# Three cross-attention layers written anew: a head's maxima in one operation, its exponentials in two halves, and a row transfer inside SBUF

## The chip, the cores and the metric

The program runs on one core of a Trainium2 chip. The metric is the device time of one execution of the whole decoder, in microseconds. PE is the matrix engine (TensorE), DVE the vector engine, ACT the scalar engine, POOL is GpSimd, and SP is the queue engine that issues nearly all DMAs here. Lines such as L722 are lines of the kernel before.

## The reference

The kernel computes a decoder of four layers, each with a self-attention, a cross-attention and a feed-forward part, on x of shape 8 x 256 x 128 (batch, query, model). The change touches three of the four cross-attentions, called L0x, L1x and L3x. Each of them computes, with 16 heads of width 8 and 512 keys from a fixed context:

```
q = layernorm(x) @ Wq ; k = ctx @ Wk ; v = ctx @ Wv          (L1x, L3x: + biases)
scores = einsum('bhqd,bhkd->bhqk', q, k) / sqrt(8)            (L3x: masked keys at -inf)
x = x + (softmax(scores) @ v, heads joined) @ Wo              (L1x, L3x: + bias)
```

## The kernel before

One batch (256 queries, 512 keys) is one pass, and there are eight. A head is only 8 wide, so PE's contraction would be nearly empty. The kernel therefore splits q and k into three bf16 parts each (POOL does it, `split`), stores them to DRAM, and reads them back stacked on top of each other in `q_stack` and `k_stack` (SP, `stack`, one DMA group for four heads). A head's scores are then one bf16 matmul over 125 stacked rows. Three more rows of `q_stack` (125 to 127) hold the negative maximum of each query, also as three bf16 parts, against ones in `k_stack`.

The scores are computed twice:

- *Queries on partitions*, 2 x (128 queries x 512 keys), only to find each query's maximum. PE writes them into `ps_ring` (L968), DVE reduces each of the two halves in an operation of its own (L722; in L3x L719, which adds the mask and takes the maximum). These are the items `s`.
- *Keys on partitions*, 4 x (128 keys x 256 queries), now with the maximum subtracted by the three extra rows. PE writes them into `ps_t` (L998; L1005 adds the mask in L3x), and ACT takes the exponential of all 1024 columns at once into `p_ring` (L861). This is `scores`.

Between the two lies the path of the maxima: after eight heads DVE negates and splits the maxima in five small operations (`negate`, L740 to L749), PE turns them (`m`, L945), DVE copies them out of PSUM (L702), SP stores them to DRAM (L544), waits, and reads them back into rows 125 to 127 (L547).

PE multiplies the exponentials with v for four heads at a time, in two halves (`values_first`, `values_second`, L1038), ACT copies the result (`outputs`, L868), PE turns it back (`norm`, L899, in two items), DVE divides by the sums (L706, L710), PE turns it again (L904), ACT copies (L800), PE projects (`project`, L1065), DVE adds to x (L763; L769 adds the bias in L1x and L3x).

Nothing schedules this: `order_by_slots` writes the order out by hand, in 16 slots, one a head, and every engine goes through the same list in that order. In a slot stand the `scores` of head u of batch b and the two `s` items of head u of batch b+1, and around them the small items at fixed slots. The PSUM buffers: `ps_ring` has three banks of 512 columns and serves every `s` half and all of x, q8, k, v, m, norm and headsT in turn; `ps_t` holds two heads of 1024 columns; `ps_o` is one bank. PE waits for the user three places back in the ring before it writes.

Of the kernel before, what the change touches and what calls it, by code (L numbers as in the profile page):

```python
# [172 lines left out]
def attention(nc, x_sb, const, w, cfg, ahead):  # L173

    H, hd, nkeys = cfg["heads"], cfg["hd"], cfg["nkeys"]
    causal, cross, rope = cfg.get("causal"), cfg.get("cross"), cfg.get("rope")  # L180
    masked, latent = cfg.get("masked"), cfg.get("latent")
    mask_each = cfg.get("mask_each")
    masked = masked or mask_each
    qk_bias, out_bias = cfg.get("qk_bias"), cfg.get("out_bias")
# [1 line left out]
    nqc = H * hd // P
    hpc = P // hd
    nkc = cfg["kchunks"]
    nkt = nkeys // P
    vcols = cfg["vcols"]  # L190
    small = hd < 32
    gh = 4 if small else hpc
    groups = H // gh
    hpu = 1 if nkeys == KX else 2
    units = H // hpu

    if causal:
        pieces = [(0, 0, 0, S), (S, 1, P, P)]
    else:
        pieces = [(S * t, t, 0, S) for t in range(nkt)]  # L200
    hcols = 2 * BANK // hpu
    used = sum(p[3] for p in pieces)
    last_unit = lambda g: ((g + 1) * gh - 1) // hpu
# [3833 lines left out]
```

## Time and profile before

| what | value |
|---|---|
| median of three runs (lowest to highest) | 2796.28 us (2781.83 to 2797.79) |
| the profiled execution's own time | 2793.18 us |
| its span, first to last instruction | 2791.4 us |
| busy: PE, DVE, ACT, POOL | 2337.3, 1611.7, 1335.3, 720.1 us |
| L0x, from its first layer-norm operation to the end of its last addition | 151.5 to 460.1 us |
| L1x, the same | 936.6 to 1248.0 us |
| L3x, the same | 2346.9 to 2692.9 us |

The three layers take 308.6 + 311.4 + 346.0 = 966 of 2791 us. The rest of the program is the same text before and after the change. PE's busy time counts a matmul from its first row to the end of its pipeline, so a busy PE may still have room.

### The profile page before, as it was taken

To read this page: it belongs to the slowest core of one execution; us is meant where nothing else is said; L and a number is where in the kernel's file an instruction comes from. 1 tells how busy PE (TensorE), PEld (TensorE's weight loads), DVE (VectorE), ACT (ScalarE), POOL (GpSimd) and SP (SyncE) were. 2 spreads that over 40 slices of the span, in tenths; PEclk is the share of its full clock that TensorE was granted. 3 is DMA by queue.
4 is the path that set the end of the run, shared out by engine and by line. 5 is a ranking of instruction groups with operands and counts; after the bars stand their busy time and mean duration, and the time that the engine had idled before them with its cause. 6 is when DMAs were issued, how large, how long until landed. Compare 5 with 4: busy or idle time off the path is not lost. (4 is left out here: it accounts for less than half of the span.)

```text
span 2791.4 us, 50125 instructions
## 1 busy us (share of the span) xinstructions
PE 2337.3 (84%) x16595; PEld 1499.5 (54%) x16595; DVE 1611.7 (58%) x5025; ACT 1335.3 (48%) x3199; POOL 720.1 (26%) x994
## 2 busy tenths in 40 slices
PE   6968988878898588862959999887969997899989
PEld 4624444745555244431746666567847774455553
DVE  4757773146666687843126666453457774877730
ACT  3735553125554245546317676432336565355442
POOL 0122210544433322200752332124411112222100
...
GB/s 77 2 71 89 86 73 125 86 64 31 32 31 16 41 90 92 90 23 80 110 83 1 1 1 2 80 119 122 135 52 2 1 2 44 90 80 71 53 18 15
DMA packets 130799, 159.36 MB, mean 57 GB/s; under 512 B 22881, under 2 KB 93035, under 8 KB 129412
## 3 DMA queue, kind: packets, MB, share of 16 engines
...
q10 hardware_dynamic: 2624, 1.32, 0.3%
...
## 5 line engine op out<-in xcount | busy, mean ns | idle before, releaser
L719 DVE CUSTOM_DVE_ANT_0 L3x_ps_ring<-L3x_ps_ring,L3x_mask_q 128x512 f32<-128x512 f32 x256 | 173.7, 707 | 62.1 <-PE L3x_ps_ring L968 48.7
L722 DVE TENSOR_REDUCE L0x_mx<-L0x_ps_ring 128x1 f32<-128x512 f32 x256 | 166.3, 685 | 59.2 <-PE L0x_ps_ring L968 58.4
L861 ACT ACTIVATE L3x_p_ring<-L3x_ps_t 128x1024 f32<-128x1024 f32 x128 | 131.0, 1024 | 140.3 <-PE L3x_ps_t L1005 140.3
L722 DVE TENSOR_REDUCE L1x_mx<-L1x_ps_ring 128x1 f32<-128x512 f32 x256 | 165.6, 685 | 45.5 <-PE L1x_ps_ring L968 44.6
L861 ACT ACTIVATE L1x_p_ring<-L1x_ps_t 128x1024 f32<-128x1024 f32 x128 | 130.3, 1025 | 105.4 <-PE L1x_ps_t L998 104.5
L861 ACT ACTIVATE L0x_p_ring<-L0x_ps_t 128x1024 f32<-128x1024 f32 x128 | 130.5, 1025 | 94.8 <-PE L0x_ps_t L998 94.2
L1381 ACT ACTIVATE L2a_probs<-L2a_ps_s,L2a_top 128x256 f32<-128x256 f32 x256 | 117.8, 472 | 79.2 <-DVE L2a_top L1331 79.2
L998 PE MATMUL L3x_ps_t<-L3x_q_stack,L3x_k_stack 128*128 128x256 bf16 x512 | 120.1, 275 | 5.5 <-ACT L3x_p_ring L861 5.4
L1381 ACT ACTIVATE L3a_probs<-L3a_ps_s,L3a_top 128x128 f32<-128x128 f32 (+1 forms) x256 | 104.0, 422 | 38.4 <-DVE L3a_top L1327 36.3
L1005 PE MATMUL L3x_ps_t<-L3x_mask_k,const_ident_bf 128*128 128x256 bf16 x512 | 119.4, 274 | 0.0
L968 PE MATMUL L0x_ps_ring<-L0x_k_stack,L0x_q_stack 125*128 125x512 bf16 x256 | 98.3, 409 | 23.4 <-DVE L0x_mx L722 17.1
L968 PE MATMUL L1x_ps_ring<-L1x_k_stack,L1x_q_stack 125*128 125x512 bf16 x256 | 97.4, 404 | 23.1 <-DVE L1x_mx L722 17.1
L968 PE MATMUL L3x_ps_ring<-L3x_k_stack,L3x_q_stack 125*128 125x512 bf16 x256 | 96.5, 406 | 13.2 <-DVE L3x_mx L719 9.2
L1265 POOL COPY L3a_wide<-L3a_inverse 128x128 f32<-128x128 f32 x128 | 33.8, 293 | 225.4 <-DVE L3a_inverse L1344 225.4
L1327 DVE CUSTOM_DVE_ANT_0 L3a_ps_s<-L3a_ps_s,const_causal_min 128x128 f32<-128x128 f32 (+1 forms) x256 | 83.8, 389 | 12.0 <-PE L3a_ps_s L1460 11.9
L1331 DVE TENSOR_REDUCE L2a_top<-L2a_ps_s 128x2 f32<-128x512 f32 x128 | 81.9, 681 | 12.5 <-PE L2a_ps_s L1460 12.5
L1761 PE MATMUL L1a_ps_p<-const_max_rows,const_ones_bf 128*128 128x512 bf16 x265 | 76.1, 397 | 13.8 <-DVE L1a_w_cs L3265 13.8
L998 PE MATMUL L0x_ps_t<-L0x_q_stack,L0x_k_stack 128*128 128x256 bf16 x512 | 78.6, 277 | 5.6 <-ACT L0x_p_ring L861 5.6
L998 PE MATMUL L1x_ps_t<-L1x_q_stack,L1x_k_stack 128*128 128x256 bf16 x512 | 77.9, 276 | 5.6 <-ACT L1x_p_ring L861 5.6
L1349 DVE TENSOR_TENSOR L2a_oT<-L2a_ps_o,L2a_spread 128x256 f32<-128x256 f32 x64 | 27.1, 423 | 95.9 <-ACT L2a_spread L1398 83.6
L2290 DVE TENSOR_TENSOR L2f_hid<-L2f_gated,L2f_ps 128x256 f32<-128x256 f32 (+1 forms) x93 | 38.8, 420 | 74.2 <-ACT L2f_gated L2351 74.1
L1038 PE MATMUL L1x_ps_o<-L1x_p_ring,L1x_v 128*32 128x256 f32 x1024 | 69.5, 390 | 10.4 <-ACT L1x_p_ring L861 6.6
...
## 6 DMA issues: line engine op xcount, KB each, us to landing
...
L0f_w<-L0f_in_w SPq DMA_DIRECT2D x32, 256.0 KB, 7.5
...
L1f_w<-L1f_in_w SPq DMA_DIRECT2D x32, 256.0 KB, 3.1
kept_x<-ctxT SPq DMA_DIRECT2D x24, 256.0 KB, 3.2
```

The lines of the kernel that those rows point to most:

```text
L719: dve.tensor_tensor_reduce(bank, bank, mask_q[:, qt, :], 1.0, 2 * MASKED, ALU.add, ALU.max, accum_out=mx[:, qt, h:h + 1]).then_inc(took_se ...
L722: dve.tensor_reduce(mx[:, qt, h:h + 1], bank, AX, ALU.max).then_inc(took_sem(n), 1)
L861: act.activation(pr, pt, ACT.Exp, scale=scale).then_inc(exp_done.sem, 1)
L968: last = pe.matmul(out, queries[:, t * P:(t + 1) * P], keys[:, 0:seen_keys], start=True, stop=small or not masked)
L998: last = pe.matmul(out, keys[:, t * P:(t + 1) * P], queries[:, q0:q0 + nq], start=True, stop=small and not masked)
L1005: last = pe.matmul(out, const["ident_bf"][:], mask_k[:, par if mask_each else 0, t, q0:q0 + nq], start=False, stop=True)
L1038: last = pe.matmul(outputs(g, par)[rows, 0, q0:q0 + nq], val, prob, start=(i == 0), stop=(i == len(pieces) - 1), skip_group_check=True)
L1327: last = dve.tensor_tensor_reduce(span, span, const["causal_min"][:, S - keys_of(t):S], 1.0, -2 * MASKED, ALU.add, ALU.min, accum_out=top[ ...
L1331: dve.tensor_reduce(top[:, slot, j, :], bank.rearrange("p (t k) -> p t k", t=QT), AX, ALU.min).then_inc(top_done, 1)
L1381: last = act.activation(probs[:, n % P_RING, t, 0:keys_of(t)], ps_s[:, n % s_banks, S * t:S * t + keys_of(t)], ACT.Exp, scale=-1.0, bias=t ...
L1761: pe.matmul(bank, const["ones_bf"][:], wide, start=True, stop=True)
L2290: dve.tensor_tensor(hid[0:rows, n % 2, i, :], gated[0:rows, m % H_RING, :], h_bank(m)[0:rows, TILE:2 * TILE], ALU.mult).then_inc(h_out, 1)
```

## The change

`attention` becomes `attention_cross`, which serves only these three layers. It computes the same. What is different:

- **Maxima.** PE writes both halves of a head's scores into one slot of `ps_s` (two slots of two banks), and DVE reduces both in one operation over 1024 columns. In L3x it stays at two operations of 512.
- **Exponentials.** `ps_t` is now three banks of 512 columns. A head is two items `t` (u, 0) and (u, 1), each two matmuls (four with the mask), and each has an exponential of 512 columns. The small items x, q, k, m and turned take their turn in the same three banks; v, norm and y take theirs in `ps_s`.
- **The path of the maxima.** `negate` is four operations, ACT copies the turned maxima, and SP moves them with three DMAs from the SBUF tile `m_rows` into the three rows of `q_stack`; the tensor in DRAM is gone.
- **Small work.** `norm` is one item of eight transposes with one reciprocal; the addition to x is one operation of 256 columns; the bias of the output is added by POOL, early.
- **Order.** A slot is: t (u, 0), phase 1, t (u, 1), phase 2, s, phase 3, with head s of one batch beside head (s - 13) mod 16 of the batch before or the same. The layers are written out without a loop (L0x and L1x had one). Counters of semaphores start at zero and need no first increment.

The places of the small items, in slots from a batch's first `s`:

```diff
-            after_scores = {0: [("negate", 1, 0)], 1: [("ln", 0, 2)], 3: [("outputs", 3, -1)], 7: [("outputs", 0, 0)],
-                            8: [("negate", 0, 1)], 12: [("outputs", 1, 0)], 15: [("outputs", 2, 0)]}
...
+    for kind, k, time, phase in (("ln", 0, -19, 1), ("ln_rest", 0, -18, 1), ("x", 0, -16, 3), ("q", 0, -14, 2), ("k", 0, -13, 2),
+                                 ("split", 0, -13, 3), ("stack", 0, -7, 3), ("stack", 1, -6, 3), ("stack", 2, -5, 3),
+                                 ("stack", 3, -3, 3), ("v", 0, 3, 3), ("negate", 0, 7, 3), ("m", 0, 9, 3),
+                                 ("negate", 1, 15, 3), ("m", 1, 17, 3)):
+        put(kind, k, time, phase)
+    for g in range(GROUPS):
+        ends = LAG + GH * g + GH - 1
+        put("values_first", g, ends + 2, 3)
+        put("values_second", g, ends + 3, 2)
+        put("outputs", g, ends + 4, 1)
+    put("norm", 0, LAG + 22, 2)
+    put("turned", 0, LAG + 25, 1)
+    put("y", 0, LAG + 26, 2)
+
+    both = []
+    for s in range(H):
+        u, off = (s - LAG) % H, 1 if s >= LAG else 0
+        both.append(("t", (u, 0), off))
+        both += places.get((s, 1), [])
+        both.append(("t", (u, 1), off))
+        both += places.get((s, 2), [])
+        both.append(("s", s, 1))
+        both += places.get((s, 3), [])
```

The buffers, and what PE waits for before it writes into one:

```diff
-        ps_ring = ps("ps_ring", [P, banks, BANK])
-        ps_t = ps("ps_t", [P, 2, 2 * BANK])
-        ps_o = ps("ps_o", [P, 4 - banks, 2, S])
+        ps_s = ps("ps_s", [P, S_SLOTS, 2, BANK])
+        ps_t = ps("ps_t", [P, T_BANKS, BANK])
+        ps_o = ps("ps_o", [P, 2, S])
...
+                    if o in t_place and t_place[o] >= T_BANKS:
+                        wait_out(pe, t_users[t_place[o] - T_BANKS])
+                    if o in s_place and s_place[o] >= S_SLOTS:
+                        wait_out(pe, s_users[s_place[o] - S_SLOTS])
```

Maxima, exponentials and the path between them (T_BANKS is 3, S_SLOTS 2, HALF 8):

```diff
-                                dve.tensor_reduce(mx[:, qt, h:h + 1], bank, AX, ALU.max).then_inc(took_sem(n), 1)
+                            last = dve.tensor_reduce(mx[:, :, k], s_bank(o), AX, ALU.max)
...
-                        act.activation(pr, pt, ACT.Exp, scale=scale).then_inc(exp_done.sem, 1)
+                        act.activation(p_ring[:, u % RING, j * BANK:(j + 1) * BANK], t_bank(o), ACT.Exp, scale=scale).then_inc(out["t"].sem, 1)
...
-                            dve.tensor_copy(m_rows[:, a, 0 if small else par, :], bank.bitcast(BF16)[:, 0:S]).then_inc(took_sem(n), 1)
+                        act.activation(m_rows[:, k], t_bank(o).bitcast(BF16)[:, 0:S], ACT.Copy).then_inc(out["m"].sem, 1)
...
-                        sp.dma_start(m_dram[half].rearrange("i h k -> (i h) k"), m_rows[0:3 * H, half, 0]).then_inc(
-                            m_stored[half].sem, 16)
-                        wait_step(sp, m_stored[half], b, 16)
-                        sp.dma_start(q_stack[MAX_ROW:MAX_ROW + 3, par, heads], m_dram[half][:, heads]).then_inc(
-                            m_stacked[half].sem, 16)
+                        for i in range(3):
+                            sp.dma_start(q_stack[MAX_ROW + i:MAX_ROW + i + 1, par, heads],
+                                         m_rows[H * i + HALF * k:H * i + HALF * (k + 1), k]).then_inc(m_stacked[k].sem, 16)
```

PE's order in L0x, before, from the item k of one batch to the second `norm` item; the rows L968 are halves of a head's maxima pass:

```order
L925 MATMUL L0x_ps_ring<-kept_x 128x512
L968 MATMUL L0x_ps_ring<-L0x_k_stack,L0x_q_stack 128x512
L1038 MATMUL L0x_ps_o<-L0x_p_ring,L0x_v 32x256 x8
L998 MATMUL L0x_ps_t<-L0x_q_stack,L0x_k_stack 128x256 x4
L968 MATMUL L0x_ps_ring<-L0x_k_stack,L0x_q_stack 128x512
L1038 MATMUL L0x_ps_o<-L0x_p_ring,L0x_v 32x256 x8
L899 MATMUL L0x_ps_ring<-const_ident,L0x_oT 128x128 x4
L968 MATMUL L0x_ps_ring<-L0x_k_stack,L0x_q_stack 128x512
L998 MATMUL L0x_ps_t<-L0x_q_stack,L0x_k_stack 128x256 x4
L968 MATMUL L0x_ps_ring<-L0x_k_stack,L0x_q_stack 128x512
L899 MATMUL L0x_ps_ring<-const_ident,L0x_oT 128x128 x4
```

And now, from item q in slot 2 to slot 4 (L601 is the maxima pass, L620 the two `t` items, L634 values, L643 norm, L591 v):

```order
L582 MATMUL L0x_ps_t<-L0x_xT,kept_x 128x256
L601 MATMUL L0x_ps_s<-L0x_k_stack,L0x_q_stack 128x512 x2
L634 MATMUL L0x_ps_o<-L0x_p_ring,L0x_v 32x256 x8
L620 MATMUL L0x_ps_t<-L0x_q_stack,L0x_k_stack 128x256 x4
L587 MATMUL L0x_ps_t<-kept_x 128x512
L634 MATMUL L0x_ps_o<-L0x_p_ring,L0x_v 32x256 x8
L643 MATMUL L0x_ps_s<-const_ident,L0x_oT 128x128 x8
L601 MATMUL L0x_ps_s<-L0x_k_stack,L0x_q_stack 128x512 x2
L591 MATMUL L0x_ps_s<-kept_x 128x128 x4
L620 MATMUL L0x_ps_t<-L0x_q_stack,L0x_k_stack 128x256 x4
```

What moved: k, the second values half, norm and v all stand in slot 3 now, with one maxima pass between norm and v, where two-and-a-half slots held them with a half pass between nearly every two.

DVE's order in L0x now, in slots 3 to 9 (L441 is the reduction of a head, L473 and L477 the division, L487 the addition to x, L451 to L458 `negate`):

```order
L473 RECIPROCAL L0x_inverse<-L0x_ps_s 128x32
L477 TENSOR_TENSOR L0x_heads_out<-L0x_ps_s,L0x_inverse 128x128 x2
L441 TENSOR_REDUCE L0x_mx<-L0x_ps_s 128x2 x4
L487 TENSOR_TENSOR x_sb<-x_sb,L0x_ps_s 128x256
L441 TENSOR_REDUCE L0x_mx<-L0x_ps_s 128x2
L451 TENSOR_SCALAR L0x_mparts<-L0x_mx 128x2x8
L453 SCALAR_TENSOR_TENSOR L0x_mparts<-L0x_mx,L0x_mparts 128x2x8
L455 SCALAR_TENSOR_TENSOR L0x_mrest<-L0x_mx,L0x_mparts 128x2x8
L458 TENSOR_TENSOR L0x_mparts<-L0x_mrest,L0x_mparts 128x2x8
L441 TENSOR_REDUCE L0x_mx<-L0x_ps_s 128x2 x5
```

What moved: whole heads stand between the small pieces, the copy of the turned maxima is gone from DVE, and so is one of the five `negate` operations.

SP's order in L3x before, around the first eight heads' maxima (L544, L547) and the stacks of the next batch (L559, L564):

```order
L538 DMA L3x_k_dram<-L3x_k_parts 128x3x512
L544 DMA L3x_m_dram<-L3x_m_rows 48x256
L547 DMA L3x_q_stack<-L3x_m_dram 3x2048
L559 DMA L3x_q_stack<-L3x_q_dram 24x1024 x3
L564 DMA L3x_k_stack<-L3x_k_dram 24x2048 x3
```

And now:

```order
L341 DMA L3x_k_dram<-L3x_k_parts 128x3x512
L358 DMA L3x_q_stack<-L3x_q_dram 24x1024 x3
L363 DMA L3x_k_stack<-L3x_k_dram 24x2048 x3
L347 DMA L3x_q_stack<-L3x_m_rows 1x8x256 x3
L358 DMA L3x_q_stack<-L3x_q_dram 24x1024 x3
```

What moved: the first group of stacks of the next batch now stands ahead of the row transfer, which is three DMAs of eight pieces each, with no wait between them.

## Rows read from the trace of the kernel before

**Rows 1.** The page's costliest group: busy, mean ns of one, idle before it.

```profile
L719 DVE CUSTOM_DVE_ANT_0 L3x_ps_ring<-L3x_ps_ring,L3x_mask_q 128x512 f32<-128x512 f32 x256 | 173.7, 707 | 62.1 <-PE L3x_ps_ring L968 48.7
```

**Rows 2.** Copies of the turned heads, one a batch: first and last start show the period.

```profile
L800 ACT ACTIVATE L0x_headsT<-L0x_ps_ring x2: 392/392/392, 287.3 to 319.7; 128x256 f32<-128x256 f32 x2
...
L800 ACT ACTIVATE L1x_headsT<-L1x_ps_ring x2: 392/392/392, 1070.1 to 1103.1; 128x256 f32<-128x256 f32 x2
...
L800 ACT ACTIVATE L3x_headsT<-L3x_ps_ring x2: 392/392/392, 2492.1 to 2529.5; 128x256 f32<-128x256 f32 x2
```

**Rows 3.** Busy time of the engines over three batches each of L0x and L3x.

```profile
core 0: us, PE busy (x) PEld busy (x) DVE busy (x) ACT busy (x) POOL busy (x), PEclk, DMA share, GB/s
269.30:366.50 97.20, 87.40 (x772) 46.79 (x769) 75.41 (x175) 57.30 (x76) 22.86 (x27) 1.00 0.31 92
...
2472.40:2584.50 112.10, 104.79 (x963) 66.30 (x960) 85.28 (x291) 57.24 (x72) 22.87 (x27) 1.00 0.25 75
```

**Rows 4.** Timeline of PE in one batch of L0x: start, time, line, tiles, count.

```profile
307.64 1.16 PE L939 MATMUL L0x_ps_ring<-kept_x 128*128 128x128 f32 x8
308.64 0.60 PE L998 MATMUL L0x_ps_t<-L0x_q_stack,L0x_k_stack 128*128 128x256 bf16 x4
309.08 0.38 PE L968 MATMUL L0x_ps_ring<-L0x_k_stack,L0x_q_stack 125*128 125x512 bf16 x1
309.30 0.60 PE L915 MATMUL L0x_ps_ring<-L0x_xT,kept_x 128*128 128x256 f32 x2
309.73 0.38 PE L968 MATMUL L0x_ps_ring<-L0x_k_stack,L0x_q_stack 125*128 125x512 bf16 x1
...
310.84 1.12 PE L925 MATMUL L0x_ps_ring<-kept_x 128*128 128x512 f32 x2
311.80 0.38 PE L968 MATMUL L0x_ps_ring<-L0x_k_stack,L0x_q_stack 125*128 125x512 bf16 x1
312.11 1.07 PE L1038 MATMUL L0x_ps_o<-L0x_p_ring,L0x_v 128*32 128x256 f32 x16
313.11 0.61 PE L998 MATMUL L0x_ps_t<-L0x_q_stack,L0x_k_stack 128*128 128x256 bf16 x4
```

**Rows 5.** Timeline of DVE in the same batch.

```profile
300.70 0.17 DVE L740 TENSOR_SCALAR L0x_mparts<-L0x_mx 128x16 bf16<-128x16 f32 x1
...
301.76 1.29 DVE L722 TENSOR_REDUCE L0x_mx<-L0x_ps_ring 128x1 f32<-128x512 f32 x2
302.97 0.48 DVE L627 BATCH_NORM_STATS2 L0x_stats<-x_sb 128x6 f32 x2
...
303.86 1.29 DVE L722 TENSOR_REDUCE L0x_mx<-L0x_ps_ring 128x1 f32<-128x512 f32 x2
305.07 0.59 DVE L640 TENSOR_SCALAR L0x_xn<-x_sb,L0x_mean_var,L0x_rstd 128x128 f32 x2
...
315.95 0.29 DVE L710 TENSOR_TENSOR L0x_heads_out<-L0x_ps_ring,L0x_inverse 128x128 f32<-128x128 f32 x1
```

**Rows 6.** Timeline of ACT in the same batch.

```profile
300.86 1.94 ACT L861 ACTIVATE L0x_p_ring<-L0x_ps_t 128x1024 f32<-128x1024 f32 x2 [0.51 <-PE L0x_ps_t L998]
...
308.92 0.60 ACT L844 ACTIVATE L0x_v<-L0x_ps_ring 128x512 f32<-128x512 f32 x1 [0.94 <-PE L0x_ps_ring L939]
```

**Rows 7.** PE's write of a head's scores, and the exponential that waited for it.

```profile
296.43 0.61 PE L998 MATMUL L0x_ps_t<-L0x_q_stack,L0x_k_stack 128*128 128x256 bf16 x4
...
297.08 1.02 ACT L861 ACTIVATE L0x_p_ring<-L0x_ps_t 128x1024 f32<-128x1024 f32 x1 [0.79 <-PE L0x_ps_t L998]
```

**Rows 8.** SP's wait in L0x for the first hop: in total, times, longest.

```profile
SPq L547 <- DMA L0x_m_dram<-L0x_m_rows: 22.1, 16, 3.3
```

**Rows 9.** Start of the exponentials of L0x, and the last addition of the layer.

```profile
L861 ACT ACTIVATE L0x_p_ring<-L0x_ps_t x128: 1018/1023/1045, 200.7 to 450.8; 128x1024 f32<-128x1024 f32 x128
...
L763 DVE TENSOR_TENSOR x_sb<-x_sb,L0x_ps_o x2: 279/284/289, 459.6 to 459.8; 128x128 f32<-128x128 f32 x2
```

**Rows 10.** The page's DMA issues: KB each, median us from issue to landing.

```profile
L0f_w<-L0f_in_w SPq DMA_DIRECT2D x32, 256.0 KB, 7.5
```

More of the change, by code:

```diff
@@ L170, in plan_fidelity, with attention_cross, put @@
         a.take("tail_" + n, shape, loaded=False)
[L173 to L184, printed above, removed]
-    scale = cfg["scale"]
[L186 to L203, printed above, removed]
+def attention_cross(nc, x_sb, const, w, cfg, ahead):
+    H, HD, KT = 16, 8, KX // P
+    qk_bias, out_bias, masked = cfg.get("qk_bias"), cfg.get("out_bias"), cfg.get("masked")
+    scale = cfg["scale"]
+    GH = 4
+    GROUPS = H // GH
+    HALF = H // 2
+    T_BANKS, S_SLOTS = 3, 2
+    places = {}
+    def put(kind, k, time, phase):
+        places.setdefault((time % H, phase), []).append((kind, k, 1 - time // H))
+    for kind, k, time, phase in (("ln", 0, -19, 1), ("ln_rest", 0, -18, 1), ("x", 0, -16, 3), ("q", 0, -14, 2), ("k", 0, -13, 2),
[20 more added lines that the diff above has]
+        both += places.get((s, 3), [])
+    order = [(kind, k, seq + off) for seq in range(-3, B + 3) for kind, k, off in both if 0 <= seq + off < B]
+    t_users = [o for o in order if o[0] in ("t", "x", "q", "k", "m", "turned")]
+    s_users = [o for o in order if o[0] in ("s", "v", "norm", "y")]
+    t_place = {o: n for n, o in enumerate(t_users)}
+    s_place = {o: n for n, o in enumerate(s_users)}
+    assert len(order) == len(set(order))
@@ L312, in attention @@
-        later = {"m": 2, "norm": 3, "headsT": 3}
-        if small:
-            later["v"] = 4
-        stage = [0 if n < early else later.get(it[0], 1) for n, it in enumerate(items)]
-        full = [sem.step(f"full_{st}_", max(1, stage.count(st))) for st in range(5)]
-        took = {(who, st): sem.step(f"{who}_took_{st}_", max(1, sum(i[2] == who and stage[n] == st for n, i in enumerate(items))))
-                for who in ("act", "dve") for st in range(5)}
-        def item(kind, which=0):
-            return [n for n, i in enumerate(items) if i[0] == kind][which]
@@ L324, in made @@
-        def made(eng, b, n):
-            wait_step(eng, full[stage[n]], b, sum(stage[m] == stage[n] for m in range(n + 1)))
-        def taken(eng, b, n):
-            key = (items[n][2], stage[n])
-            wait_step(eng, took[key], b, sum((items[m][2], stage[m]) == key for m in range(n + 1)))
-        def took_sem(n):
-            return took[items[n][2], stage[n]].sem
-        src_loaded = sem.step("src_loaded", 16)
-        ln_done = sem.step("ln_done", 3 * QT + 1)
-        ln_pool = sem.step("ln_pool", 1)
```

924 lines of the change are left out of this document (283 added, 641 removed).

## The prediction

> **What bounds the kernel now.** I read the period of a batch first. The copies of the turned heads come once a batch: 319.7 - 287.3 = 32.4 us in L0x, 33.0 in L1x, 37.4 in L3x [rows 2]. Eight batches of that, with a start and an end, are the 966 us of the three layers. The busy times over three such periods come next [rows 3]: in L0x PE has 87.4 of 97.2 us, DVE 75.4, ACT 57.3; in L3x PE 104.8 of 112.1. So no engine but PE is near its limit, at full clock (PEclk 1.00), and the question is what PE's 32.4 us consist of.
>
> The timeline of PE answers that [rows 4]. When nothing holds it, the next group starts before the last one's pipeline is empty, so I take start to start: the four `scores` matmuls 0.44 us, half a maxima pass 0.22, v 1.00, q 0.43, k 0.96, and a half of the values 1.00, plus 0.09 to get into one (a maxima half is followed by values after 0.31 instead of 0.22). One batch of L0x is then 16 x 0.44 + 32 x 0.22 + 8 x 1.09 + (1.00 + 0.43 + 0.96) = 7.0 + 7.0 + 8.7 + 2.4 = 25.1 us, plus the small transposes (x, m, norm, turned) and the projection, some 18 matmul steps of 0.11 = 2.0: **27.1 us**. The mask of L3x adds 64 steps of 0.11 = 7.0: 34.1 us. PE therefore loses 5.3 us a batch in L0x, 5.9 in L1x and 3.3 in L3x, to waits for DVE and ACT and to the empty pipelines behind them. Nothing in the change makes PE's own work less; these losses are all that it can win, plus something at the two ends of a layer.
>
> **The change, part by part.**
>
> *One reduction for a head.* Two reductions of 512 queued behind each other take 1.29 us from the first start to the last end, and 1.21 (302.97 - 301.76) until the next operation starts [rows 5]; the second costs 0.60, of which 512 columns can be at most that. Three take 2.01 at worst. The trace has no reduction of 1024 columns. Its bounds are 1.29 (no better than the pair) and 1.07 (if all fixed time fell away: 0.60 less some 0.07 for each half). I take 1.13 queued and 1.22 where DVE waited, since one fixed part of about 0.1 goes. That saves 16 x 0.08 = 1.3 us of DVE a batch. In L3x the operation stays (707 ns each [rows 1]), so nothing.
>
> *The small work of DVE.* `negate` took 1.06 us from its first operation to the next reduction [rows 5]; with four operations, two of them independent, 0.75. The copy of the turned maxima leaves (2 x 0.28). The layer norm's pieces stay at 0.89 and 0.6. The division takes three operations of about 0.29 instead of four. All of this lies on DVE, which has slack on average: it counts only through PE's waits below.
>
> *Halved exponentials.* Two of 1024 columns queued behind each other take 1.94 us, so the second adds 0.92; a copy of 512 columns takes 0.60 [rows 6]. A queued half then takes 0.60 - 0.10 = 0.50 and an isolated one 0.60. ACT's batch grows by 32 x 0.50 - 16 x 0.92 = 1.3 us at best and 32 x 0.60 - 16 x 1.02 = 2.9 at worst, plus 2 x 0.38 for the maxima's copies: from 19.1 to 21 to 23 us, under PE's 27. It is a cost where PE runs through short slots. Its gain is that a bank comes free after 0.6 instead of 1.02 us.
>
> *PE's waits in the new order.* I walked one batch of L0x slot by slot with these durations, 0.17 us for PE's pipeline to empty and 0.05 for a handoff (PE ends at 297.04, the exponential starts at 297.08 [rows 7]). A slot without values is 0.88 us of PE, less than DVE's 1.13 and ACT's 1.0; one with values is 1.97. The order pairs them two by two, so PE runs into the other two after each second short slot:
> - slots 7 to 10: the addition, `negate` 0 and four reductions meet. DVE ends head 7's `negate` 2.2 us after PE's s7, m waits for it, and s10 waits for s8's reduction until 3.45 us. PE loses 1.1.
> - slots 12 to 14: the layer norm (0.89) before s13. PE loses 0.5.
> - slots 0 to 2: ACT has four halves, an output, x and m, 3.4 us, against 2.1 of PE. PE loses 1.0.
> - slot 3: norm stands in one of the two slots of `ps_s`, and v, two places on, must wait until DVE has divided: three operations of 0.29, 0.6 of it in sight.
> - slots 4 to 6: exponentials behind v, an output and the turned heads. PE loses 0.9.
>
> Together 4.1 us, period 27.1 + 4.1 = **31.2** against 32.4. In L1x ACT has no v: 3.9, **31.0** against 33.0. In L3x each slot of PE is 0.44 longer, the reductions are 1.3 a slot against 1.32, and of the five only slot 3 and a bit of ACT remain, 1.0: **35.1** against 37.4. The gains are 1.2 + 2.0 + 2.3 = 5.5 us a batch, over seven periods 38.5 us.
>
> *The path of the maxima.* The first hop, to DRAM and back, made SP wait 22.1 us in 16 times, 1.4 each, 3.3 at the longest [rows 8]. It stood between slots 10 and 16, with 12 us of room, so taking it out is worth nothing by itself; it is what lets t start 13 slots after s. In the new order from m (slot 9) to t (0, 0) (slot 13) are 5.4 us. The chain: PE 0.3, ACT behind its exponentials 0.8, the copy 0.4, three issues 1.1, landing 1.4: 4.0. It fits; with the 3.3 it is 5.9 and costs 0.5. The three DMAs go out without a wait, so I count one landing. The Trainium skill speaks against such splitting: "DMA: Bandwidth & Descriptors", in "Rules for kernel authors", says to coalesce many small transfers, since under 64 KB one pays mostly overhead. What it would make here is a rival below.
>
> *The ends of a layer.* From the first exponential to the end of the last addition L0x takes 200.7 to 460.1 us, and the last exponential starts at 450.8, so 8.3 us follow its end [rows 9]. With one norm item, one division and one addition in that chain I get 6.7, and the last heads' exponentials follow each other in halves through three banks, some 3 us less. The first exponential needs thirteen heads' maxima instead of sixteen, but is held by the k split and its stack, ahead of which no row transfer may go: 0 to 4 us, I take 2.5. Sum 7 a layer, 21 us. POOL's bias (16 additions) and the missing loop cost nothing: POOL has 23 of 97 us [rows 3].
>
> **Sum.** 2793.2 (the profiled execution) - 38.5 - 21 = 2733.7; the median stands 3.1 above it: **2737 us**, 2.1% faster.
>
> **Rivals.**
> - *Packed.* My walk finds waits that the buffers absorb, and PE runs at 27.1, 27.1 and 34.1. For it: each new wait is some tenths wide. Gains 5.3 + 5.9 + 3.3 = 14.5 x 7 + 21 = 122: 2674 us.
> - *The waits are traded.* ACT's halves come isolated (0.60 each, 2.9 us more a batch) and slot 3 and the short slots cost twice what I walked, 8 us; L0x and L1x stay where they are and L3x wins a little. Against it: ACT has 40 of 97 us free [rows 3]. Only the ends remain: about 2775 us.
> - *The rows come one after another.* Three landings of 1.4 instead of one: 4.0 + 2.8 = 6.8 against 5.4, 1.4 us more in each of 24 batches, 34 us: 2771. The Trainium skill, "DMA: Bandwidth & Descriptors" ("Anatomy of one DMA"), puts about 2.0 us fixed on each; by that, an estimate, the chain would be 8.6 us and the batch 3.2 longer.
> - *Slower: the rows come late.* They are queued right behind the first stack group of the next batch. If they land as slowly as the slowest group of the profile's page, 7.5 us [rows 10], the chain is 10.1, PE stands 4.7 us at t (0, 0) in each of 24 batches, 113 us: 2850. From a landing of 5.3 us on the kernel is slower than before, from 6.4 on by over 1%. Against it: the 3.3 us at the longest.
>
> **How the numbers follow.** Chances: the forecast 0.50, packed 0.17, traded 0.20, in turn 0.07, late 0.06. The two cases on the fast side and the forecast's own spread (a wait of 2 to 6 us for my 4) give 2674 to 2775; leaving out half of "packed" and all of "late", the range is 2685 to 2790 us. One per cent, 28 us, is about what a measurement of this kernel can tell from no change. Faster by that (under 2768): the forecast, packed and a fifth of the others, 0.74. Within it: 0.20. Slower: 0.06.
>
> **What would show it.** The period from the copies of the turned heads (31.2, 31.0, 35.1); a reduction of 1024 columns at 1.13 to 1.22 us; exponentials of 0.60 with every second queued; PE idle before v for DVE's division, before m and s10 for DVE, and before the second t in slots 1 and 2 for ACT; no wait of PE's for `m_rows`' DMAs. The prediction is wrong if PE waits for a DMA at t (0, 0), if the reduction costs 1.3 or more, or if the waits of a batch sum to under 2 or over 6 us.

## The result

The changed kernel takes 2728.5 us in the median of 8 runs (2726.0 to 2734.1), the kernel before 2795.1 us in the runs beside them: ratio 0.977, 95% interval [0.975, 0.979]. It is 2.3% faster. The profiled execution has a span of 2724.3 us against 2791.4.

I compare the traces by cutting each layer at the first exponential, at the first exponential of its last batch, and at the first work of the next layer (us, from the starts of these instructions):

| | L0x | L1x | L3x | sum of the change |
|---|---|---|---|---|
| start, up to the first exponential | 49.2 → 44.1 | 49.5 → 42.7 | 52.0 → 45.5 | -18.4 |
| seven batches | 228.3 → 213.9 | 228.6 → 212.1 | 257.9 → 241.6 | -47.2 |
| last batch and what follows | 31.8 → 31.8 | 34.0 → 32.2 | 37.1 → 36.0 | -2.9 |

That is 68.5 us; the rest of the program takes 1.4 us more. A second trace of the changed kernel has 1.6 us less in the three starts together and 1.0 us less in the bodies, so a microsecond or two between two traces means nothing.

First the steady batches. The copies of the turned heads, three in each row (against [rows 2]):

```profile
L558 ACT ACTIVATE L0x_headsT<-L0x_ps_t x3: 458/458/458, 273.1 to 335.6; 128x256 f32<-128x256 f32 x3
...
L558 ACT ACTIVATE L1x_headsT<-L1x_ps_t x3: 445/445/445, 1036.4 to 1098.3; 128x256 f32<-128x256 f32 x3
...
L558 ACT ACTIVATE L3x_headsT<-L3x_ps_t x3: 378/378/378, 2436.4 to 2506.5; 128x256 f32<-128x256 f32 x3
```

Two periods each: 31.3, 31.0 and 35.1 us. The busy times over three periods of L0x and of L3x, against [rows 3]:

```profile
261.00:354.80 93.80, 88.90 (x770) 43.51 (x769) 67.69 (x108) 60.29 (x130) 22.99 (x27) 1.00 0.32 92
2423.80:2529.10 105.30, 103.68 (x963) 65.28 (x962) 78.21 (x267) 61.46 (x127) 24.90 (x30) 1.00 0.28 81
```

PE does the same matmuls in 93.8 us instead of 97.2. DVE has 8 us less to do in three batches of L0x, and ACT 3 us more. Groups of the profile's page, the first against [rows 1]:

```profile
L438 DVE CUSTOM_DVE_ANT_0 L3x_ps_s<-L3x_ps_s,L3x_mask_q 128x512 f32<-128x512 f32 x256 | 169.9, 718 | 38.3 <-PE L3x_ps_s L601 37.2
...
L441 DVE TENSOR_REDUCE L0x_mx<-L0x_ps_s 128x2 f32<-128x1024 f32 x128 | 152.2, 1220 | 40.4 <-PE L0x_ps_s L601 39.4
L542 ACT ACTIVATE L0x_p_ring<-L0x_ps_t 128x512 f32<-128x512 f32 x256 | 140.7, 622 | 66.0 <-PE L0x_ps_t L620 66.0
```

A reduction of 1024 columns takes 1.22 us, a halved exponential 0.62. What they cost queued stands in the timeline of DVE for slots 7 to 9 of one batch, and PE beside it:

```profile
308.15 0.42 DVE L487 TENSOR_TENSOR x_sb<-x_sb,L0x_ps_s 128x256 f32<-128x256 f32 x1 [1.96 <-PE L0x_ps_s L656]
308.58 1.23 DVE L441 TENSOR_REDUCE L0x_mx<-L0x_ps_s 128x2 f32<-128x1024 f32 x1
309.84 0.17 DVE L451 TENSOR_SCALAR L0x_mparts<-L0x_mx 128x16 bf16<-128x16 f32 x1
...
310.34 0.17 DVE L458 TENSOR_TENSOR L0x_mparts<-L0x_mrest,L0x_mparts 128x16 bf16<-128x16 f32 x1
310.44 3.48 DVE L441 TENSOR_REDUCE L0x_mx<-L0x_ps_s 128x2 f32<-128x1024 f32 x3
```

```profile
309.25 0.60 PE L620 MATMUL L0x_ps_t<-L0x_q_stack,L0x_k_stack 128*128 128x256 bf16 x4
309.86 0.61 PE L601 MATMUL L0x_ps_s<-L0x_k_stack,L0x_q_stack 125*128 125x512 bf16 x2
310.66 0.27 PE L608 MATMUL L0x_ps_t<-const_ident_bf,L0x_mparts 128*128 128x128 bf16 x2 [0.19 <-ACT L0x_p_ring L542]
310.77 0.82 PE L620 MATMUL L0x_ps_t<-L0x_q_stack,L0x_k_stack 128*128 128x256 bf16 x4
311.71 0.60 PE L601 MATMUL L0x_ps_s<-L0x_k_stack,L0x_q_stack 125*128 125x512 bf16 x2
312.25 1.07 PE L634 MATMUL L0x_ps_o<-L0x_p_ring,L0x_v 128*32 128x256 f32 x16
```

Three reductions in 3.48 us are 1.13 for a queued one; `negate` takes 0.60 us to the next reduction. PE's steps at their own pace would be 2.85 us from 308.38 to the values of slot 10, which came at 312.25, so 1.02 us are lost. PE stood 0.19 us of it before m, for a bank that ACT had to free. The rest goes by DVE: s9 (309.86) and s10 (311.71) each start just behind the end of the reduction that frees their slot.

The start of a layer is where much of the rest came from, and where something is left. SP at the first batches of L0x, and the first t of the layer:

```profile
187.62 0.36 SPq L341 DMA_DIRECT2D L0x_k_dram<-L0x_k_parts  x1
188.09 1.59 SPq L358 DMA_DIRECT2D L0x_q_stack<-L0x_q_dram  x3
190.30 1.10 SPq L363 DMA_DIRECT2D L0x_k_stack<-L0x_k_dram  x3
191.45 2.18 SPq L347 DMA_DIRECT2D L0x_q_stack<-L0x_m_rows  x3
```

```profile
194.90 1.01 PE L620 MATMUL L0x_ps_t<-L0x_q_stack,L0x_k_stack 128*128 128x256 bf16 x4 [3.74 <-DMA L0x_q_stack<-L0x_m_rows]
```

The rows were copied at 187.1 and go out at 191.45, behind the next batch's first stack group. PE waits 3.74 us for them (4.7 in L1x, 2.4 in L3x) at the first batch of the layer; in no later batch does it wait for them. In the steady batch above m's rows are copied from 310.99 to 311.42 and issued here, the last 2.7 us before the t that needs them (slot 13, at 316.11):

```profile
311.44 2.01 SPq L347 DMA_DIRECT2D L0x_q_stack<-L0x_m_rows  x3
313.56 1.22 SPq L358 DMA_DIRECT2D L0x_q_stack<-L0x_q_dram  x3
```

The exponentials of L0x and its last addition, against [rows 9]:

```profile
L542 ACT ACTIVATE L0x_p_ring<-L0x_ps_t x256: 592/618/686, 195.5 to 433.1; 128x512 f32<-128x512 f32 x128
...
440.12 0.42 DVE L487 TENSOR_TENSOR x_sb<-x_sb,L0x_ps_s 128x256 f32<-128x256 f32 x1 [1.84 <-PE L0x_ps_s L656]
```

From the end of the last exponential (433.7) to the end of the addition are 6.8 us, before 8.3. But from the first to the last exponential of the last batch are 23.7, 23.7 and 27.6 us, before 21.7, 23.8 and 26.2. The 23.8 of L1x before holds a stretch at the lower clock (granted clock 0.93 over that batch); in the run "before, copy by ACT", at 1.00, it is 22.3.

### The profile page after: what moved, and what is told of

It is laid out like the page before. It is cut to its first block and busy times, and to the rows that moved or that the text cites. A ratio compares the mean times of both kernels' runs of the same rounds, so it can differ in the third digit from the quotient of the medians.

```text
span 2724.3 us, 48587 instructions
## 1 busy us (share of the span) xinstructions
PE 2319.3 (85%) x16595; PEld 1478.3 (54%) x16595; DVE 1547.0 (57%) x4593; ACT 1363.3 (50%) x3631; POOL 729.0 (27%) x1007
## 5 line engine op out<-in xcount | busy, mean ns | idle before, releaser
L542 ACT ACTIVATE L3x_p_ring<-L3x_ps_t 128x512 f32<-128x512 f32 x256 | 142.1, 598 | 115.8 <-PE L3x_ps_t L622 115.0
L438 DVE CUSTOM_DVE_ANT_0 L3x_ps_s<-L3x_ps_s,L3x_mask_q 128x512 f32<-128x512 f32 x256 | 169.9, 718 | 38.3 <-PE L3x_ps_s L601 37.2
L542 ACT ACTIVATE L1x_p_ring<-L1x_ps_t 128x512 f32<-128x512 f32 x256 | 140.6, 621 | 89.3 <-PE L1x_ps_t L620 89.3
L441 DVE TENSOR_REDUCE L0x_mx<-L0x_ps_s 128x2 f32<-128x1024 f32 x128 | 152.2, 1220 | 40.4 <-PE L0x_ps_s L601 39.4
L542 ACT ACTIVATE L0x_p_ring<-L0x_ps_t 128x512 f32<-128x512 f32 x256 | 140.7, 622 | 66.0 <-PE L0x_ps_t L620 66.0
L441 DVE TENSOR_REDUCE L1x_mx<-L1x_ps_s 128x2 f32<-128x1024 f32 x128 | 152.1, 1220 | 30.6 <-PE L1x_ps_s L601 29.4
L620 PE MATMUL L3x_ps_t<-L3x_q_stack,L3x_k_stack 128*128 128x256 bf16 x512 | 121.4, 276 | 2.7 <-DMA L3x_q_stack<-L3x_m_rows 2.4
L620 PE MATMUL L0x_ps_t<-L0x_q_stack,L0x_k_stack 128*128 128x256 bf16 x512 | 85.6, 276 | 9.1 <-DMA L0x_q_stack<-L0x_m_rows 3.7
L620 PE MATMUL L1x_ps_t<-L1x_q_stack,L1x_k_stack 128*128 128x256 bf16 x512 | 85.0, 277 | 9.7 <-DMA L1x_q_stack<-L1x_m_rows 4.7
L601 PE MATMUL L0x_ps_s<-L0x_k_stack,L0x_q_stack 125*128 125x512 bf16 x256 | 80.7, 399 | 11.4 <-DMA L0x_k_stack<-L0x_k_dram 6.3
L601 PE MATMUL L3x_ps_s<-L3x_k_stack,L3x_q_stack 125*128 125x512 bf16 x256 | 81.2, 400 | 9.9 <-DMA L3x_k_stack<-L3x_k_dram 5.7
L601 PE MATMUL L1x_ps_s<-L1x_k_stack,L1x_q_stack 125*128 125x512 bf16 x256 | 80.0, 395 | 11.0 <-DMA L1x_k_stack<-L1x_k_dram 6.3
L1044 PE MATMUL L2a_ps_s<-L2a_kT,L2a_qT 64*128 64x256 f32 x512 | 73.6, 406 | 4.0 <-ACT L2a_probs L965 4.0
```

What stands on the lines that cost most here:

```text
L438: last = dve.tensor_tensor_reduce(span, span, mask_q[:, t, :], 1.0, 2 * MASKED, ALU.add, ALU.max, accum_out=mx[:, t, k:k + 1])
L441: last = dve.tensor_reduce(mx[:, :, k], s_bank(o), AX, ALU.max)
L542: act.activation(p_ring[:, u % RING, j * BANK:(j + 1) * BANK], t_bank(o), ACT.Exp, scale=scale).then_inc(out["t"].sem, 1)
L601: last = pe.matmul(s_bank(o)[:, t, :], q_stack[0:MAX_ROW, par, k, t * P:(t + 1) * P], k_stack[0:MAX_ROW, par, k, :], start=True, stop=True)
L620: last = pe.matmul(dst, k_stack[:, par, u, kt * P:(kt + 1) * P], q_stack[:, par, u, :], start=True, stop=not masked)
L1044: last = pe.matmul(ps_s[:, n % s_banks, S * t:S * t + keys_of(t)], qT[rows, par, c, t * P:(t + 1) * P], kT[rows, par, cfg["kchunk"](c), 0: ...
```

## The experiments

The ratios are to the kernel before on the same chip. Two chips were used, so ratios are to be compared, not microseconds. The periods are those between the copies of the turned heads in the middle of a layer.

| run | us | ratio to before | periods L0x, L1x, L3x |
|---|---|---|---|
| changed kernel, again | 2730.0 | 0.9766 [0.9751, 0.9782] | 31.3, 31.0, 35.1 |
| order alone | 2774.5 | 0.9910 [0.9895, 0.9925] | 33.1, 32.9 to 34.7, 36.5 to 38.1 |
| two reductions | 2734.9 | 0.9772 [0.9759, 0.9786] | 31.5, 31.3, 35.1 |
| copy by DVE | 2763.0 | 0.9869 [0.9854, 0.9884] | 32.7 to 34.3, 32.4, 36.5 |
| rows by DRAM | 2733.5 | 0.9761 [0.9747, 0.9776] | 31.3, 31.0, 35.1 |
| v at 4 | 2729.6 | 0.9760 [0.9747, 0.9773] | 31.1, 30.9, 35.1 |
| small places moved | 2730.3 | 0.9755 [0.9738, 0.9772] | 31.1, 30.8, 35.0 |
| rows first | 2723.2 | 0.9734 [0.9721, 0.9747] | 31.3, 31.0, 35.1 |
| before, copy by ACT | 2796.0 | 0.9992 [0.9983, 1.0002] | 32.5, 33.0, 37.4 |
| copy by DVE, later | 2731.0 | 0.9776 [0.9762, 0.9789] | 31.4, 31.1, 35.1 |
| rows, v, ln, m | 2716.8 | 0.9729 [0.9716, 0.9743] | 31.0, 30.7, 35.1 |
| the same, k at 8 | 2716.0 | 0.9714 [0.9700, 0.9727] | 30.3 to 31.3, 30.1, 35.0 |

**The order alone.** Three edits are undone together: two reductions for a head in L0x and L1x, the copy by DVE, and the rows through DRAM (all as in the diffs below). All the rest of the change stays: the order, and also its PSUM slots, the halved exponentials, `negate` in four operations, one `norm` item, one addition and the bias on POOL. "The order" below means all of these together; no run takes the order apart from them.

> The changed kernel with only its new order, its three and two PSUM slots and its halved exponentials left: in L0x and L1x a head's maxima come again from two reductions of 512 columns, the turned maxima are copied by VectorE, and the rows go to a DRAM tensor and back. Theory (the order carries the gain): where DVE is the late one (slots 8 to 10) three more reductions cost 0.1 us each and the copy 0.3, so 0.6 us a batch in L0x and L1x and 0.3 in L3x, 12 us; the hop adds 1.4 us to each of three first exponentials, 4 us: some 2744 us, 0.982 of the kernel before. Rival (the three edits beside the order carry it): DVE gets back 1.3 us of reductions and 0.56 us of copies a batch, and if PE waits for all of it, 16 x 1.9 + 8 x 0.6 = 35 us, and the hop 1.4 us in 24 batches another 34: 2797 us, no gain left (1.00).

Measured 0.991: neither the theory's 0.982 nor the rival's 1.00. Against the changed kernel it is 1.4% or 40 us slower, two and a half times the 16 us that I gave the three edits. Its L0x period, 33.1 us, is longer than before the change. Its seven batches take 230.2, 228.9 and 251.1 us (before 228.3, 228.6, 257.9), its starts 45.2, 44.6 and 45.4. So the order with what stays beside it shortens the starts by 15.5 us and the body of L3x by 7, and the bodies of L0x and L1x not at all.

The trace also shows why its periods are uneven. The rows now come late: PE waits for them in five batches of L1x after the first, 0.3 to 0.65 us each, and once 1.4 us in L3x:

```profile
2462.87 0.27 PE L623 MATMUL L3x_ps_t<-L3x_q_stack,L3x_k_stack 128*128 128x256 bf16 x1 [1.41 <-DMA L3x_q_stack<-L3x_m_dram]
```

And in one later batch of L0x and two of L1x the granted clock is 0.95, which costs some 1.6 us each (see the copy by DVE below).

**Two reductions.**

```diff
-last = dve.tensor_reduce(mx[:, :, k], s_bank(o), AX, ALU.max)
+for t in range(QT):
+    last = dve.tensor_reduce(mx[:, t, k:k + 1], s_bank(o)[:, t, :], AX, ALU.max)
```

> The changed kernel with one edit undone: two reductions of 512 columns for a head in L0x and L1x (1.29 us a pair, 1.21 queued) in place of one of 1024 (1.22, 1.14 queued). Theory (DVE is late in one or two places of a batch only): three to four reductions of a batch stand in PE's way, 0.07 to 0.1 us each, so 0.3 us in 16 batches, 5 us: 2733 us, 0.978 of the kernel before. Rival (DVE sets the period everywhere): 16 x 0.08 = 1.3 us a batch, 21 us: 2749 us, 0.984.

Measured 0.9772, the changed kernel 0.9766: the intervals do not tell them apart. The periods in L0x and L1x are 0.2 to 0.3 us longer, as the theory had it.

**Copy by DVE.**

```diff
+                    if kind == "m":
...
+                        dve.tensor_copy(m_rows[:, k], t_bank(o).bitcast(BF16)[:, 0:S]).then_inc(out["m"].sem, 1)
...
-                        act.activation(m_rows[:, k], t_bank(o).bitcast(BF16)[:, 0:S], ACT.Copy).then_inc(out["m"].sem, 1)
```

> The changed kernel with one edit undone: VectorE copies the turned maxima, in the same two places of the order. Theory: at slot 9 DVE is already late, the copy stands behind the reduction of head 9 and adds 0.3 us to the wait of slot 10 in 24 batches, while at slot 1 ACT loses 0.38 us of work in a place where PE waits for ACT, which gives up to 0.3 back: 0 to 7 us more, some 2732 us, 0.978 of before. Rival (it is DVE's relief that the whole change lives on): 0.56 us in 24 batches and the chain longer, 13 us or more: 2742 us or more. Rival (ACT is what the order has too much of): 9 us faster, 2719 us.

Measured 0.9869, 28 us slower than the changed kernel. The theory was wrong, and the 13 us of the rival (the gain is DVE's relief) were far too few. PE shows the place, in slots 1 and 2:

```profile
300.69 0.60 PE L601 MATMUL L0x_ps_s<-L0x_k_stack,L0x_q_stack 125*128 125x512 bf16 x2
301.12 0.28 PE L608 MATMUL L0x_ps_t<-const_ident_bf,L0x_mparts 128*128 128x128 bf16 x2
301.24 0.87 PE L620 MATMUL L0x_ps_t<-L0x_q_stack,L0x_k_stack 128*128 128x256 bf16 x4
303.40 0.70 PE L582 MATMUL L0x_ps_t<-L0x_xT,kept_x 128*128 128x256 f32 x2 [1.29 <-DVE L0x_m_rows L463]
```

```profile
300.08 0.17 DVE L451 TENSOR_SCALAR L0x_mparts<-L0x_mx 128x16 bf16<-128x16 f32 x1
...
300.79 2.36 DVE L441 TENSOR_REDUCE L0x_mx<-L0x_ps_s 128x2 f32<-128x1024 f32 x2
303.07 0.28 DVE L463 COPY L0x_m_rows<-L0x_ps_t 128x256 bf16<-128x256 bf16 x1
```

q is the third user of `ps_t` after m, so it needs m's bank. m is written at 301.12, but DVE, which is behind with `negate` 1 and the reductions of s0 and s1, copies it at 303.07. Such a wait stands six times in each layer, 1.2 to 1.6 us long, 23.2 us in all, and it is most of the 1.4 us by which the periods grew.

Two periods of L0x are longer still, 34.3 us, with the same waits. In both the clock granted to PE fell for a stretch, right behind q's wait, to the lower of its two levels (1.2 GHz for 2.4). Here are two periods side by side, then q of the second one and the maxima pass behind it, which takes 1.06 us where those above take 0.60:

```profile
300.49:333.17 32.68, 29.73 (x257) 14.50 (x258) 22.97 (x39) 19.85 (x42) 7.66 (x9) 1.00 0.31 88
333.17:367.50 34.33, 31.38 (x257) 14.91 (x258) 22.98 (x39) 19.87 (x42) 7.66 (x9) 0.95 0.29 84
```

```profile
336.08 1.12 PE L582 MATMUL L0x_ps_t<-L0x_xT,kept_x 128*128 128x256 f32 x2 [1.30 <-DVE L0x_m_rows L463]
337.00 1.06 PE L601 MATMUL L0x_ps_s<-L0x_k_stack,L0x_q_stack 125*128 125x512 bf16 x2
```

That is 1.65 us lost to the clock, and 1.6 in the period that follows. The waits and the clock together are 26.5 of the 28 us. Behind most of q's waits the clock did not fall; in the changed kernel, which has none of these waits, every steady batch has 1.00.

**Rows by DRAM.**

```diff
...
-for i in range(3):
-    sp.dma_start(q_stack[MAX_ROW + i:MAX_ROW + i + 1, par, heads],
-                 m_rows[H * i + HALF * k:H * i + HALF * (k + 1), k]).then_inc(m_stacked[k].sem, 16)
+sp.dma_start(m_dram[k].rearrange("i h k -> (i h) k"), m_rows[0:3 * H, k]).then_inc(m_stored[k].sem, 16)
+wait_tally(sp, m_stored[k], b, 16)
+sp.dma_start(q_stack[MAX_ROW:MAX_ROW + 3, par, heads], m_dram[k][:, heads]).then_inc(m_stacked[k].sem, 16)
```

> The changed kernel with one edit undone: the rows of the maxima go to a DRAM tensor in one DMA, SP waits, and come back in one DMA. Theory (between m and the first t of a half are 5.4 us, and the chain of 4.0 gets 1.4 longer, less the two issues saved): nothing in a steady batch, 1.4 us at each layer's first exponential: 4 us more, 2732 us, 0.978 of before. Rival (the order can only have its lag of 13 slots without the hop): 1.4 us or more in each of 24 batches, 34 us: 2762 us or more, 0.988.

Measured 0.9761: no difference, and the steady periods are the same to the tenth. The theory holds there. From the first issue to the end of the last are 1.6 us with the hop (the store, the wait for it, the load) and 2.0 us with three transfers, so fewer issues pay the hop back. The three starts together are 134.6 us, against 132.3 and 130.7 in the two traces of the changed kernel; 4 us more were expected.

**v at 4.** One number: `("v", 0, 3, 3)` becomes `("v", 0, 4, 3)`.

> The changed kernel with v issued one slot later (time 4 in place of 3), so that norm, s3 and s4 stand between norm's slot of ps_s and its next use by v. Theory (v waits for DVE's division, 0.54 us idle and 0.69 us start to start in every batch): the wait goes, and v's 1.0 us of PE in a short slot lets ACT catch up: 0.7 us in 24 batches, 17 us faster than the changed kernel: some 2712 us, 0.971 of before; the periods 30.6, 30.3 and 34.4. Rival (the wait moves on): ACT sets slots 4 to 6 from its own start, and in L3x nothing else waits: 0 to 5 us, 2725 us, 0.976.

Measured 0.9760, with periods 0.1 to 0.2 us shorter in L0x and L1x and the same in L3x. That is the rival: the wait moves on. PE still waits before v, now for the reduction of s3 in place of the division:

```profile
302.05 1.16 PE L591 MATMUL L0x_ps_s<-kept_x 128*128 128x128 f32 x8 [0.53 <-DVE L0x_mx L441]
```

**Small places moved.** `("ln", 0, -21, 1)`, `("x", 0, -17, 3)`, `("m", 1, 18, 3)`.

> The changed kernel with three small places moved: the layer norm's statistics at time -21 in place of -19 (slot 11, where PE is longer than DVE, in place of 13), x at -17 (slot 15) and the second half's m at 18 (slot 2) in place of -16 and 17. Theory (each cluster's loss is the small work inside it): slots 12 to 14 lose 0.4 us less, slots 0 to 2 0.4 to 0.8 us less of 0.93: 1.0 us in the 16 batches of L0x and L1x, 0.3 in L3x, 18 us faster than the changed kernel: some 2710 us, 0.970. Rival (m has no room): between m at slot 2 and the first t of heads 8 to 15 at slot 5 are some 4.9 us against the chain of 4.0; if q, now ahead of m on ACT, and the issues make it 5.5, PE waits 0.6 us in 24 batches and the gain is half: 2724 us, 0.975.

Measured 0.9755: again no difference beyond the intervals, with periods 0.1 to 0.2 us shorter. The rival's wait for the rows is not there in steady batches, so neither account holds: the losses did not add up as I had them. At the start of a layer x now stands ahead of the first scores and waits there up to 7.5 us for DVE.

**Rows first.** `("m", 0, 9, 3)` stands ahead of `("stack", 0, -7, 3)` in the table.

> The changed kernel with SP's order at slot 9 turned round: the three row transfers of the first half ahead of the first stack group of the next batch. Theory (at the start of a layer SP holds the rows back, with a stack group that waits for the next batch's k store and takes 3.3 us to issue, while PE stands 3.7, 4.7 and 2.4 us at the first t): that wait goes, 2 to 3 us a layer, 8 us: some 2720 us, 0.974 of before, steady periods as they are. Rival (the stacks are what is late at the start, so the next batch's scores wait instead): nothing, 2728 us, 0.977; and if the delayed stack makes PE wait for s0 in every batch, 0.5 us in 24: 2740 us.

Measured 0.9734, against 0.9766 of the changed kernel: 9 us. The theory holds: the starts are 41.7, 39.7 and 42.2 us, 8.7 less in all, the periods unchanged. PE's wait for the rows at the first t is gone in L1x and L3x, and in L0x it is down from 3.74:

```profile
194.84 1.01 PE L620 MATMUL L0x_ps_t<-L0x_q_stack,L0x_k_stack 128*128 128x256 bf16 x4 [1.24 <-DMA L0x_q_stack<-L0x_m_rows]
```

**Before, copy by ACT.** The kernel before with the `m` items given to "act" in place of "dve".

> The kernel before with one part of the change alone: ScalarE copies the turned maxima, nothing else moved. Theory (the copy matters where a buffer waits for it: in the new order q's bank does, in the old one no instruction of PE is recorded as waiting for it): no difference, 1.000 of before, 2797 us. Rival (VectorE's 0.56 us a batch are on the path in any order, as undoing it in the new order cost 28 us): 13 to 28 us faster, 0.990 to 0.995. Rival (ACT's whole exponentials of 1.02 us now delay the copy and with it the rows): up to 0.5 us a batch slower, 1.004.

Measured 0.9992 [0.9983, 1.0002], as the theory had it. The edit that is worth 28 us in one order is worth 5 us at the most in the other, and nothing that shows.

**The changed kernel again.**

> The changed kernel once more, unaltered, on the chip and beside the runs of the three that follow: every theory expects 0.977 of before, as its first runs gave (0.9752 to 0.9786). It is the measure for the small differences of the others.

Measured 0.9766.

**Copy by DVE, later.** The copy by DVE, and `("m", 1, 17, 3)` becomes `("m", 1, 18, 3)`.

> The changed kernel with the turned maxima copied by VectorE, as before in an experiment that cost 28 us, but the second half's m one slot later (time 18 in place of 17). Theory (the cost was the place: q, three users of ps_t behind m, stood 1.29 us for the bank while DVE had two reductions and negate ahead of the copy; at slot 2 q is ahead of m, PE has 1.97 us in slots 2 and 3 and DVE catches up): most of the 28 us come back, the periods fall from 32.7, 32.4 and 36.5 to within 0.4 of the changed kernel's 31.3, 31.0 and 35.1: 2736 us, 0.979. Rival (DVE's 0.28 us twice a batch and the longer chain cost it anywhere): 2755 us or more, 0.986.

Measured 0.9776 against 0.9766: the 28 us come back, and what is left lies inside the intervals. That shows the theory: the place cost them, not the engine. q is now ahead of m:

```profile
294.06 0.70 PE L582 MATMUL L0x_ps_t<-L0x_xT,kept_x 128*128 128x256 f32 x2
294.60 0.60 PE L601 MATMUL L0x_ps_s<-L0x_k_stack,L0x_q_stack 125*128 125x512 bf16 x2
295.03 0.28 PE L608 MATMUL L0x_ps_t<-const_ident_bf,L0x_mparts 128*128 128x128 bf16 x2
```

```profile
296.55 0.28 DVE L463 COPY L0x_m_rows<-L0x_ps_t 128x256 bf16<-128x256 bf16 x1
```

DVE copies 1.5 us after PE wrote, late again. But k, the next user of that bank, has values and two `t` items ahead of it, and starts only 0.2 us late (296.88).

**Rows first, v at 4, statistics at -21, m at 18.**

> The changed kernel with SP's order at slot 9 turned round (rows before the first stack group), v at time 4, the statistics at -21 and the second half's m at 18; x stays at -16, since at -17 it stood ahead of the first scores of a layer and cost 2.8 us there. Theory (each of these small gains stands by itself): 5 to 10 us from the rows, 3 from v, 3 to 6 from the two others: 2714 us, 0.970 of before, periods 30.8, 30.6 and 35.0. Rival (a wait taken out of one place is waited out in the next, whatever is moved): the rows' gain alone, 2722 us, 0.9735.

Measured 0.9729, hardly below the 0.9734 of the rows alone. That is what the rival expected, though the periods of L0x and L1x are 0.3 us shorter.

**The same with k at 8.**

```diff
...
-("k", 0, -13, 2), ("split", 0, -13, 3), ("stack", 0, -7, 3), ("stack", 1, -6, 3), ("stack", 2, -5, 3), ("stack", 3, -3, 3)
+("k", 0, -8, 2), ("split", 0, -7, 3), ("stack", 0, -5, 3), ("stack", 1, -4, 3), ("stack", 2, -3, 3), ("stack", 3, -2, 3)
```

> The kernel with rows first, v at 4, the statistics at -21 and m at 18, and in addition k at time -8 in place of -13 (slot 8 in place of 3), with split at -7 and the stack groups at -5, -4, -3 and -2. Theory (a short slot loses because PE's 0.88 us are less than DVE's 1.2, so k's 0.96 us of PE belong into one: slot 8, where four reductions and negate queue): up to 0.9 of the 1.0 us lost at slots 8 to 10 in 24 batches less what slot 3 had covered, 12 to 20 us less: 2698 us, 0.964. Rival (as with v, the wait moves to s9 or to slot 4): 0.2 us in 24 batches, 5 us: 2710 us, 0.968. Rival (the keys' split now ends at slot 10 or 11 and the first stack group lands just before s0): PE stands 1 us or more for k_stack in each batch, 2740 us or more.

Measured 0.9714, short of the theory's 0.964 and of the first rival's 0.968. The period of L1x falls to 30.1, 0.6 below the run before it; that of L3x does not. In L0x part of the gain is spent again on what the last rival named, the first stack group that lands just behind s0. PE waits for it 0.6 to 1.5 us in five batches of L0x after the first s, and 1.7 us once in L1x:

```profile
319.28 0.59 PE L601 MATMUL L0x_ps_s<-L0x_k_stack,L0x_q_stack 125*128 125x512 bf16 x2 [0.63 <-DMA L0x_k_stack<-L0x_k_dram]
```

It is the fastest kernel of this study, 0.5% below the changed one, but its interval overlaps that of the run without k's move.

## Why the prediction came close, and where it missed

The forecast was 2737 us, the result 2728.5. Step by step:

- *PE's floor and the walk through the slots:* right. Periods 31.3, 31.0 and 35.1 against 31.2, 31.0 and 35.1. In the batch of L0x shown above, the losses are 1.02 us at slots 7 to 10 (1.1 forecast), 0.42 at 12 to 14 (0.5), 0.93 at 0 to 2 (1.0), 0.69 at slot 3 for DVE's division (0.6) and 0.86 at 4 to 6 (0.9). Together they are 3.9 us, for 4.1.
- *Durations:* right for the reduction (1.13 us queued and 1.22 alone) and the exponential (0.49 queued, 0.62 on average); `negate` takes 0.60 for my 0.75. ACT's work for a batch of L0x was priced too high: it went from 19.1 to 20.1 us, and I had 21 to 23.
- *Seven equal periods:* this term was too small. The body shrank by 47.2 us, not 38.5. The first period of a layer (from the first exponential of one batch to that of the next) is 27.6, 27.5 and 32.5 us, before 35.3, 32.3 and 35.0: some 15 us less, where three steady periods give 5.4. The stretch behind the first exponential of L0x, after and before:

```profile
195.50:261.00 65.50, 62.93 (x527) 30.30 (x526) 48.40 (x77) 44.60 (x95) 15.29 (x18) 0.98 0.38 107
```

```profile
200.70:267.00 66.30, 57.45 (x463) 29.73 (x462) 49.86 (x111) 36.70 (x47) 15.26 (x18) 0.92 0.35 86
```

  PE gets 527 matmuls done for 463 and is granted 0.98 of its clock for 0.92. The first period alone, after and before:

```profile
195.52:223.10 27.58, 27.02 (x213) 12.82 (x212) 19.53 (x26) 19.61 (x42) 6.92 (x8) 0.95 0.41 112
```

```profile
200.74:236.05 35.31, 29.27 (x212) 14.73 (x213) 26.12 (x55) 18.69 (x24) 7.64 (x9) 0.85 0.44 97
```

  Outside its busy time PE has 0.6 us there for 6.0. In all three layers it is 1.2 us for 14.5, that is 13.3 less, where three steady periods give 5.8 less. The longest of the waits that are gone was for a group of `k_stack`, 2.4 us in L0x. A stretch at half clock can cost half its length: by the granted clocks that is up to 7.5 us before and 5.2 after. Taken so both times, the clock is some 2.3 of the 9.7 us (15.1 less 5.4) and the idle time the rest; this is an estimate from the traces, and no run holds the clock fixed.
- *The ends of a layer:* the sum was right and its parts wrong. I gave the starts 7.5 us and the ends 13.5; the starts gave 18.4 and the last batches with what follows 2.9. The tail after the last exponential shrank as worked out (6.8 for 6.7 us). "The last heads' exponentials follow each other in halves through three banks, some 3 us less" failed: they take 2.0, 1.4 and 1.4 us more than before, if L1x is taken at full clock (in the two traces compared above it is 0, for the low clock of the one before). ACT is idle 0.46 us for PE ahead of one of the last (432.35), so it is not short of banks there; what sets PE's pace at the end was not tried. The start gained 4.2 to 6.2 us from the first reduction to the first exponential, of which I had allowed 2.5; that thirteen heads' maxima suffice instead of sixteen fits this, but no run moves that number alone.
- *The path of the maxima:* "taking it out is worth nothing by itself" is shown for this order with the copy on ACT. From m to the first t are 5.45 us (310.66 to 316.11; 5.4 forecast). Two parts of the chain were off in opposite ways: the issues take 2.0 us and not 1.1, PE and ACT 0.8 and not 1.5; with 1.4 for a landing it is 4.2 us (4.0). The rule of the Trainium skill that I weighed, "DMA: Bandwidth & Descriptors" ("Rules for kernel authors", coalesce), does not decide here: three small DMAs at once or one and a wait and one give the same time, 0.9766 and 0.9761. The 2.0 us for a DMA that I took from the Trainium skill, "DMA: Bandwidth & Descriptors" ("Anatomy of one DMA"), are measured there on DMAs issued by GpSimd. These go out from SP. In the first batch of L0x PE started at the first t 3.45 us after the first of the three issues (191.45 to 194.90), so neither 2.0 nor 1.4 us was paid three times over. One sign that I named for being wrong did appear: PE waits for a DMA at t (0, 0), at the first batch of each layer, 10.8 us in all.
- *The copy of the maxima on ACT:* I priced it as 0.56 us of DVE's small work. Where it stands it is worth 28 us, as undoing it showed, since without it q waits 1.3 us for the bank. The forecast held because I walked the new order with the copy on ACT; I did not see that the order depends on it, and that part is luck. "It is the order that gains" would have been wrong: with its buffers and halved exponentials, but without the three edits, it gives 25 us (0.9%) of some 66 (2.34%), most of them at the starts.

The edits also do not add. Undone one by one they cost 28, 2 and 0 us, all together 40. With the copy on DVE, q waits behind DVE's queue, and what two reductions take more than one now counts: q's wait grows from 1.3 to 1.5 us, and the periods of L0x and L1x go from 32.7 and 32.4 to 33.1 and 32.9 or more. The hop counts too, as PE then waits for the rows in most batches of L1x. How much of the 10 us is each edit's was not measured.

Of the rivals, "packed" and "traded" fell with the periods; "one after another" and "late" fell because PE waited for the rows in only three of 24 batches. The late one had the right place and a real mechanism, the rows behind the stack group, but only at the first batch of each layer, where it costs the 9 us that "rows first" wins.

Two things stay open. One is what the order alone, without its PSUM slots and halved exponentials, would give. The other is why the losses in L0x and L1x resist single moves. The runs that moved v, or three small places, got 0.1 to 0.2 us of a period where 0.7 to 1.0 was expected. That a loss is handed on to the next place is shown for v only.
